# One-hot masks and per-query factors of a mixture of experts: spread over the partitions by DMA through DRAM instead of by TensorE

## The chip, the cores and the metric

The kernel runs on the 8 cores of one Trainium2 chip. Each core computes two of the 16 sequences and the cores exchange nothing. A time is that of the slowest core, in microseconds (us), for one execution. Engines are named as the profile names them: PE (TensorE, matrix products), DVE (VectorE), ACT (ScalarE), POOL (GpSimd), and SP, whose queue issues DMAs.

## The reference

A residual stream x of [16, 256, 128] goes through a half feed-forward step, an attention with a gated recurrence, a second half feed-forward step, a mixture of experts (`_L1_ffn_ref`), a gated linear attention (GLA), and the same mixture once more. The change touches the mixture:

```python
q = (x @ w_q).reshape(b, n, HEADS, DIM_HEAD).transpose(0, 2, 1, 3)      # 8 heads of 64
gates = jax.nn.sigmoid(x @ w_gate)                                      # per head, 8 experts
sel = jnp.argmax(gates, axis=-1)
gm = jax.nn.one_hot(sel, EXPERTS, dtype=x.dtype) * gates
values = jnp.einsum('bhne,ehdk,bnd->bhnk', gm, value_experts, x)
attn = jax.nn.softmax(causal(sim), axis=-1)
out = jnp.einsum('bhij,bhjk->bhik', attn, values)
out = jnp.einsum('bhne,ehkd,bhnk->bhnd', gm, output_experts, out)
return out.sum(axis=1)
```

For every head and token one of 8 experts is chosen. In the last product each token's 64 attention outputs per head go through the chosen expert's 64x128 matrix alone.

## The kernel before

Every core works through the mixture four times, runs r = 0 to 3: twice for each of its two sequences. 256 tokens are two tiles of 128, eight heads are four pairs p, and a pair fills the 128 partitions (2 x 64). A run has these parts, in the order in which PE takes them:

- **head**: for each pair the scores (`score_rows`, L1099, L1102), between them the values of all experts (`expert_values`, L1117 to L1119), from which DVE's `select` (L1272) takes those of the chosen expert. DVE finds row maxima (L1278), ACT takes exponentials (L1214).
- **probs**: the probabilities are turned (`turn_probs`, L1136), ACT copies them out (L1223), and `expert_values` and `select` go on for the other 8 steps. POOL's `weights` multiplies one-hot, gate and the reciprocal of the softmax sum into `picks`, with 64 columns (head, expert) of rounded values beside 64 of rests. `turn_picks` (L1125) transposes them at step 5 and ACT stores them as `picksT`.
- **weigh**: probabilities times values (L1148) into two PSUM banks, which ACT copies to `oT` (L1232). `oT` is a view of the buffer that the profile calls mixer_probs, as the first two `picked` buffers are of all_turned_place and the values of mixer_vaug.
- **out**: 16 steps g, each for a pair and two experts. `spread(g + 2)` (L1165) multiplies `picksT` with a constant 0/1 matrix `spread`, so that the weight of a (head, expert, token) stands on all 64 partitions of its head, in one of two PSUM banks. DVE multiplies that bank with `oT` into one of three `picked` buffers (L1302), and `expert_outputs(g)` (L1174) adds 8 matmuls' work to the accumulator bank. After step 15 DVE adds the accumulator to x (L1307).

The order on each engine is written out by hand. `beside` and `following` are generators of other stages, which are advanced at numbered points (AT_START 0, AT_HEAD 1, AT_PROBS 9, AT_WEIGH 17, AT_OUT 18 to 33). Beside run 0 go the other sequence's attention and its feed-forward step (L363, L398), beside run 1 and run 2 the GLA of a sequence (L1478 to L1490 on DVE, L1388 and L1393 on PE), beside run 3 nothing. `following` is the front of the next run: normalisation, gates and projections (L163 to L182 on DVE, L173 on POOL, L197, L992, L971 to L973 on PE, L1039 on POOL). In FRONT_AT its first PE and DVE steps stand at point 25, behind out step 7. All engines run in order, and wait for each other on semaphores. DVE's `Chain.link` waits for its own last instruction.

Of the kernel before, what the change touches and what calls it, by code (L numbers as in the profile page):

```python
# [26 lines left out]
P = 128  # L27
# [25 lines left out]
MOE_RUNS = 2 * B  # L53

# [155 lines left out]
def refine_root(dve, chain, s, z, n):  # L210
# [14 lines left out]
    "moe_masks": ("ident_bf", "mask_rows", "unit"),  # L225
# [69 lines left out]


def spread_pool(pool, k, s):

    pool.wait_ge(k.loaded["moe_masks"], 16)
    rows = k.w["unit"].rearrange("p (q j e) -> p q e j", j=2, e=NE)  # L300
    for p in range(PAIRS):
        ins = pool.tensor_copy(s.spread[:, p].rearrange("p e (j m) -> p e j m", j=2),
                               rows[:, p].unsqueeze(3).broadcast_to([P, NE, 2, EK]))
    ins.then_inc(s.spread_made, 1)
# [617 lines left out]
PICKS_AT = 5  # L922


def moe_stage(nc, k):
# [116 lines left out]
def moe_front_vector(dve, chain, k, s, r, at):  # L1042
# [23 lines left out]
    chain.link(dve.tensor_reduce(s.best[:], s.ranked[:], AX_X, ALU.max))  # L1066
    dve.tensor_tensor(s.onehot[:].rearrange("p t h e -> p (t h) e"), k.w["rank"], s.best[:].unsqueeze(2).broadcast_to(wide),
# [3 lines left out]
def moe_tensor(pe, k, s, r, beside, following):  # L1071
# [7 lines left out]
    def score_rows(p):  # L1079
# [5 lines left out]
        for h in pair:  # L1085

            if h >= 3:
                pe.wait_ge(s.exp_done, of(r, h - 2, EH))
            elif r and h < 2:
                pe.wait_ge(s.picked_ready, of(r, 0, SPREADS))  # L1090
            elif r:
                pe.wait_ge(s.x_done, r)
            elif h == 1:
                pe.wait_ge(s.gate_exp_ready, 1)
            bank = s_banks[h % 3]
            pe.matmul(bank[:, 0:P], w["ident_bf"], w["mask_rows"], start=True, stop=True)
            pe.matmul(bank[:, 2 * P:CAUSAL], w["ident_bf"], w["mask_rows"], start=False, stop=True, skip_group_check=True)
# [109 lines left out]
def moe_scalar(act, k, s, r, beside, following):  # L1207
    s_banks, e_banks = [k.bank[b] for b in S_BANKS], [k.bank[b] for b in E_BANKS]
    beside.until(AT_START)
    for h in range(EH):  # L1210
# [7 lines left out]
    for h in range(EH):  # L1218
# [20 lines left out]
def moe_pool(pool, k, s, r, beside, following):  # L1239


    def weights():
        wide = [P, TILES * EH, NE]
        whole = s.ranked[:].rearrange("p (t h) e -> p t (h e)", t=TILES)
        pool.wait_ge(s.coef_ready, r + 1)
        pool.tensor_tensor(s.coef[:], s.coef[:], s.top_gate[:], ALU.mult).then_inc(s.pool_step, 1)
        pool.wait_ge(s.pool_step, of(r, 1, 3))
        pool.tensor_tensor(s.ranked[:], s.onehot[:].rearrange("p t h e -> p (t h) e"),
                           s.coef[:].unsqueeze(2).broadcast_to(wide), ALU.mult).then_inc(s.pool_step, 1)
        pool.wait_ge(s.pool_step, of(r, 2, 3))  # L1250
        pool.tensor_copy(s.picks[:, :, 0, :], whole).then_inc(s.pool_step, 1)
        pool.wait_ge(s.pool_step, of(r, 3, 3))
        pool.tensor_tensor(s.picks[:, :, 1, :], whole, s.picks[:, :, 0, :].bitcast(F32), ALU.subtract).then_inc(s.picks_ready, 1)
# [242 lines left out]
def build(nc, dram, shapes, out):  # L1496
    k = Stage(nc, None, "all")
    with ExitStack() as stack, nc.Block() as block:
# [28 lines left out]
        k.clock_rows = k.sb("clock_rows", [P, T], mybir.dt.bfloat16)  # L1527
# [82 lines left out]
        def _(pool):  # L1610
# [130 lines left out]
```

## Time and profile before

| | us |
|---|---|
| median of 3 runs | 312.26 (311.44 to 322.56) |
| the profiled execution's own time | 312.92 |
| its span on the slowest core, 7 | 311.1 |
| spans of the other cores | 307.3 to 309.8 |

The span counts from the first to the last instruction of a core; 1.8 us of the execution's own time lie outside it. The profiled execution is 0.66 us above the median. Rows below are of core 7. In it, the out parts begin behind weigh at about 128.6, 184.2, 242.3 and 290.4 us.

### The profile page before, as it was taken

The page shows a single profiled execution, that of the slowest core. Times are in us where ns is not written, and L with a number is a line of the kernel's source. Part 1 is how long each engine was busy: PE and PEld are TensorE (multiplying, and loading weights), DVE is VectorE, ACT ScalarE, POOL GpSimd, SP SyncE. Part 2 cuts the span into 40 slices and gives each one's busy share as a digit, 9 for nine tenths or more (in the row PEclk, how much of TensorE's full clock was granted, in tenths as well). Part 3 has the DMA queues.
Part 4 walks back from the last instruction along what each step waited for, and adds up shares of the span by engine and source line. Part 5 has one row for each costly group of instructions (what it writes and reads, how often), then busy time and mean ns, then how long its engine had stood idle before and what let it go on. Part 6 is the DMA issues. An engine that isn't in the chain of part 4 may idle for free.

```text
span 311.1 us, 5257 instructions; the slowest of 8 cores (307.3 to 311.1 us)
## 1 busy us (share of the span) xinstructions
PE 279.7 (90%) x2049; PEld 215.9 (69%) x2049; DVE 206.9 (67%) x456; ACT 126.1 (41%) x360; POOL 65.5 (21%) x77
## 2 busy tenths in 40 slices
PE   6976697988688999899999889899998989999996
PEld 4555494435565568799867569896675879767896
DVE  2649779835353656664878977479698755787563
ACT  1164237461256776203259521304961313366100
POOL 4303019940160010100001450100054110001000
PEclk9599598599679999999999999999997999999999
DMA  7993000000000000000000000000000000000000
GB/s 135 353 319 136 0 2 0 1 2 0 0 3 0 2 1 2 0 0 2 2 1 1 2 0 2 0 2 0 0 4 0 0 2 0 19 0 1 2 2 17
DMA packets 2249, 7.91 MB, mean 25 GB/s; under 512 B 176, under 2 KB 1328, under 8 KB 1968
## 3 DMA queue, kind: packets, MB, share of 16 engines
q1 hardware_dynamic: 2224, 7.57, 8.0%
q8 instruction: 16, 0.26, 0.4%
q14 instruction: 9, 0.07, 0.1%
HBM read 7.31 MB, written 0.26 MB: 24 GB/s over the span
## 4 chain that ended last, share of the span: by engine, by line
PE 61%; DVE 23%; ACT 6%; issue 5%; DMA 2%; POOL 1%; SPq 0%; DVEq 0%; ACTq 0%
PE bank L1174 16%; DVE all_states L485 5%; PE bank L1165 5%; PE bank L1117 4%; DVE mixer_vaug L1272 4%; PE bank L813 3%; PE bank L1148 3%; PE bank L1119 3%; PE bank L1118 3%; DMA all_pack_ffn<-in_ffn 2%; PE bank L797 2%; PE bank L1136 2%; PE bank L190 2%; PE bank L1102 2%; PE bank L1099 2%
## 5 line engine op out<-in xcount | busy, mean ns | idle before, releaser
L1272 DVE COPY_PREDICATED mixer_vaug<-moe_onehot,bank 128x512 f32<-128x512 uint32 x64 | 45.3, 725 | 12.8 <-PE bank L1119 12.4
L1174 PE MATMUL bank<-all_pack_moe_o,all_turned_place 128*128 128x128 f32 x352 | 46.4, 275 | 0.0
L1174 PEld LDWEIGHTS bank<-all_pack_moe_o,all_turned_place 128*128 128x128 f32 x352 | 43.0, 191 | 0.0
L1302 DVE TENSOR_TENSOR all_turned_place<-bank,mixer_probs 128x512 f32<-128x512 f32 x44 | 29.7, 686 | 15.2 <-PE bank L1165 10.5
L1214 ACT ACTIVATE mixer_probs<-bank,moe_minus_max 128x128 f32<-128x128 f32 x64 | 26.1, 416 | 33.4 <-DVE moe_minus_max L1278 33.4
L190 PE MATMUL bank<-all_clock_rows 128*128 128x256 bf16 x203 | 33.7, 312 | 1.1 <-POOL all_clock_rows L238 1.1
L1117 PE MATMUL bank<-all_experts_high,moe_n_high 128*128 128x512 f32 x64 | 30.8, 481 | 3.8 <-DVE mixer_vaug L1272 3.8
L1165 PE MATMUL bank<-moe_picksT,moe_spread 128*128 128x256 f32 x128 | 30.0, 321 | 0.5
L1223 ACT ACTIVATE all_turned_place<-bank,moe_top_gate 128x256 f32<-128x256 f32 x64 | 23.4, 421 | 11.7 <-PE bank L1136 11.6
L190 PEld LDWEIGHTS bank<-all_clock_rows 128*128 128x128 bf16 x203 | 20.4, 110 | 10.7 <-issue 4.6
L485 DVE TENSOR_TENSOR_SCAN all_states<-all_decay,all_states 128x256 f32<-128x256 f32 x32 | 27.6, 904 | 0.0
L1118 PE MATMUL bank<-all_low_moe_v,moe_n_high 128*128 128x512 f32 x64 | 25.4, 397 | 0.0
L1119 PE MATMUL bank<-all_experts_high,moe_n_low 128*128 128x512 f32 x64 | 25.3, 396 | 0.0
L1278 DVE TENSOR_REDUCE moe_minus_max<-bank 128x1 f32<-128x128 f32 x64 | 18.4, 349 | 10.3 <-PE bank L1102 10.2
L173 POOL TENSOR_TENSOR all_rstd<-all_var_eps,all_minus_half 128x2 f32<-128x2 f32 x12 | 8.4, 700 | 77.2 <-DVE all_var_eps L168 77.1
L1165 PEld LDWEIGHTS bank<-moe_picksT,moe_spread 128*128 128x128 f32 x128 | 20.0, 195 | 3.7 <-DVE all_turned_place L1302 2.1
L1174 PE MATMUL bank<-all_pack_moe_o,moe_picked 128*128 128x128 f32 x160 | 21.1, 275 | 0.0
L1117 PEld LDWEIGHTS bank<-all_experts_high,moe_n_high 128*128 128x128 f32 x64 | 12.0, 188 | 11.9 <-DVE mixer_vaug L1272 7.4
L1302 DVE TENSOR_TENSOR moe_picked<-bank,mixer_probs 128x512 f32<-128x512 f32 x20 | 13.7, 687 | 9.2 <-PE bank L1165 9.1
L1174 PEld LDWEIGHTS bank<-all_pack_moe_o,moe_picked 128*128 128x128 f32 x160 | 19.5, 191 | 0.0
L494 POOL TENSOR_TENSOR all_prod<-all_states,all_qT 128x1024 f32<-128x1024 f32 x6 | 14.2, 2368 | 18.3 <-DVE all_states L485 18.3
L1136 PE MATMUL bank<-all_pack_ffn,mixer_probs 128*128 128x128 f32 x96 | 16.2, 277 | 1.0 <-ACT mixer_probs L1214 1.0
(218 smaller groups left out, 498.8 us busy)
## 6 DMA issues: line engine op xcount, KB each, us to landing
all_pack_moe_v<-in_moe_v SPq DMA_DIRECT2D x1, 2048.0 KB, 17.1
all_pack_moe_o<-in_moe_o SPq DMA_DIRECT2D x1, 2048.0 KB, 20.8
all_pack_mix_back<-in_mix_back SPq DMA_DIRECT2D x1, 640.0 KB, 9.6
all_pack_moe_front<-in_moe_front SPq DMA_DIRECT2D x1, 608.0 KB, 10.8
all_pack_mix_front<-in_mix_front SPq DMA_DIRECT2D x1, 581.5 KB, 8.3
all_pack_gla<-in_gla SPq DMA_DIRECT2D x1, 520.5 KB, 22.1
all_pack_ffn<-in_ffn SPq DMA_DIRECT2D x1, 355.0 KB, 6.8
all_x<-in_x SPq DMA_DIRECT2D x1, 256.0 KB, 3.5
```

The costliest lines, as they stand in the source:

```text
L190: pe.matmul(k.bank[bank][:, T:2 * T], k.clock_rows[:, 0:P], k.clock_rows[:], start=fresh, stop=True, skip_group_check=True)
L485: dve.tensor_tensor_scan(s.M[:, e, :], s.decay[:, n, :], s.kv[:, e, :], 0.0, ALU.mult, ALU.add).then_inc(s.scan_done, 1)
L1117: pe.matmul(out, high, k.experts_high[:, e, :], start=True, stop=False)
L1118: pe.matmul(out, high, k.experts_low[:, e, :], start=False, stop=False)
L1119: pe.matmul(out, low, k.experts_high[:, e, :], start=False, stop=True).then_inc(s.experts_ready, 1)
L1136: ins = pe.transpose(s_banks[h % 2][:, b * P:(b + 1) * P], s.probs[:, h, b * P:(b + 1) * P], w["ident"])
L1165: ins = pe.matmul(s_banks[g % 2][:, j * T:(j + 1) * T], s.spread[:, p, e + j, :], s.picksT[:], start=True, stop=True)
L1174: ins = pe.matmul(acc[:, t * C:(t + 1) * C], s.picked[g % 3][:, j, t * P:(t + 1) * P], w["moe_o"][:, p, e + j, :], start=(g == 0 and j == ...
L1214: ins = act.activation(s.probs[:, h, at], s_banks[h % 3][:, at], ACT.Exp, bias=s.minus_max[:, h, t:t + 1], accum_out=s.sums[:, t * EH + h: ...
L1223: ins = act.activation(s.probsT[:, h, at], s_banks[h % 2][:, at], ACT.Copy, scale=s.top_gate[:, t * EH + h:t * EH + h + 1])
L1272: dve.copy_predicated(s.values[:, t, :, :], s.onehot[:, t, :, e:e + 1].bitcast(U32).broadcast_to([P, EH, EK]), e_banks[j % 2][:, :].rearra ...
L1302: dve.tensor_tensor(s.picked[g % 3], s_banks[g % 2][:, :].rearrange("p (j t) -> p j t", t=T), s.oT[:, g // (NE // 2), :].unsqueeze(1).broa ...
```

## The change

The weights are no longer spread by PE. The one-hot (without gate or factor) is transposed by PE behind the first pair's scores (`turn_masks`, 2 matmuls), ACT copies it out as 64 rows of 256 bf16 values (`masksT`), and SP stores it in DRAM, waits, and issues 8 loads, one for each head, each of which reads the head's 8 rows (4 KB) 64 times, once for every partition: 2 MB in all, into `masks`. The factor (reciprocal of the sum times gate) is made by DVE, transposed by PE behind probs step 3 (`turn_coefs`), copied by ACT, stored by two DMAs and loaded by two, 256 KB each, in pieces of 1 KB (`coefs`). DVE multiplies the weigh banks with `coefs` into `oT`, in place of ACT's copies, at out steps 0 and 2; and it makes `picked` from `masks` and `oT`, both in SBUF. `spread`, `picks`, POOL's four steps and the constants `unit` and `spread` with their set-up on POOL (L302) are gone.

```diff
@@ -222,7 +223,7 @@
...
@@ -292,16 +293,6 @@
         ins = dve.tensor_scalar(k.l2_scale[:, 0, t, :], f.t3[:], ROOT_SCALE ** 0.5, None, ALU.mult)
     chain.link(ins)
     dve.tensor_scalar(k.exp_shift[:], k.exp_shift[:], -1.0, None, ALU.mult).then_inc(f.shift_ready, 1)
-
-
-def spread_pool(pool, k, s):
-
-    pool.wait_ge(k.loaded["moe_masks"], 16)
-    rows = k.w["unit"].rearrange("p (q j e) -> p q e j", j=2, e=NE)
-    for p in range(PAIRS):
-        ins = pool.tensor_copy(s.spread[:, p].rearrange("p e (j m) -> p e j m", j=2),
-                               rows[:, p].unsqueeze(3).broadcast_to([P, NE, 2, EK]))
-    ins.then_inc(s.spread_made, 1)
 
 
 def split_scalar(act, k, at):
...
-PICKS_AT = 5
+COEFS_AT = 3
...
-    s.picks = s.sb("picks", [P, TILES, 2, EH * NE], F32R)
-    s.picksT = s.sb("picksT", [P, T], F32R)
-    s.spread = s.sb("spread", [P, PAIRS, NE, P], F32R)
+    s.masksT = s.sb("masksT", [EH * NE, T], BF16)
+    s.coefsT = s.sb("coefsT", [TILES * EH, P])
+    s.masks = s.sb("masks", [P, PAIRS, NE, T], BF16)
+    s.coefs = s.sb("coefs", [P, PAIRS, T])
+    s.masks_out = nc.dram_tensor("masks_out", (EH * NE, T), BF16, kind="Internal").ap()
+    s.coefs_out = nc.dram_tensor("coefs_out", (EH, T), F32, kind="Internal").ap()
     s.coef = s.sb("coef", [P, TILES * EH])
...
     chain.link(dve.tensor_reduce(s.best[:], s.ranked[:], AX_X, ALU.max))
+    if r:
+        dve.wait_ge(s.masks_turned, r)
     dve.tensor_tensor(s.onehot[:].rearrange("p t h e -> p (t h) e"), k.w["rank"], s.best[:].unsqueeze(2).broadcast_to(wide),
                       ALU.is_equal).then_inc(s.onehot_ready, 1)
...
@@ -1087,7 +1083,7 @@
             if h >= 3:
                 pe.wait_ge(s.exp_done, of(r, h - 2, EH))
             elif r and h < 2:
-                pe.wait_ge(s.picked_ready, of(r, 0, SPREADS))
+                pe.wait_ge(s.probsT_ready, of(r, 0, EH))
...
-    def turn_picks():
-
-        pe.wait_ge(s.picks_ready, r + 1)
+    def turn_masks():
+
+        pe.wait_ge(s.onehot_ready, r + 1)
+        if r:
+            pe.wait_ge(s.x_done, r)
         for t in range(TILES):
-            ins = pe.transpose(s_banks[2][:, t * P:(t + 1) * P], s.picks[:, t].rearrange("p s m -> p (s m)").bitcast(F32),
-                               w["ident"])
-        ins.then_inc(s.picks_turned, 1)
+            ins = pe.transpose(s_banks[2][0:EH * NE, t * P:(t + 1) * P], s.onehot[:, t].rearrange("p h e -> p (h e)"), w["ident"])
+        ins.then_inc(s.masks_turned, 1)
+
+    def turn_coefs():
+
+        pe.wait_ge(s.coef_ready, r + 1)
+        pe.wait_ge(s.exp_done, of(r, EH, EH))
+        pe.transpose(s_banks[2][0:TILES * EH, T:T + P], s.coef[:], w["ident"]).then_inc(s.coefs_turned, 1)
...
-    def spread(g):
-
+    def expert_outputs(g):
 
         if g == 0:
-            pe.wait_ge(s.picksT_ready, r + 1)
-        if g < 2:
-            pe.wait_ge(s.probsT_ready, of(r, EH - 1 + g, EH))
-        else:
-            pe.wait_ge(s.picked_ready, of(r, g - 1, SPREADS))
-        p, e = g // (NE // 2), 2 * (g % (NE // 2))
-        for j in range(2):
-            ins = pe.matmul(s_banks[g % 2][:, j * T:(j + 1) * T], s.spread[:, p, e + j, :], s.picksT[:], start=True, stop=True)
-        ins.then_inc(s.spread_ready, 1)
-
-    def expert_outputs(g):
-
+            pe.wait_ge(s.coefsT_ready, r + 1)
         pe.wait_ge(s.picked_ready, of(r, g + 1, SPREADS))
         p, e = g // (NE // 2), 2 * (g % (NE // 2))
...
     for p in range(PAIRS):
+        if p == 1:
+            pe.wait_ge(s.masksT_ready, r + 1)
         score_rows(p)
+        if p == 0:
+            turn_masks()
         for h in (2 * p, 2 * p + 1):
             expert_values(h)
             beside.until(AT_HEAD + h)
     for h in range(EH):
         turn_probs(h)
         expert_values(EH + h)
-        if h == PICKS_AT:
-            turn_picks()
+        if h == COEFS_AT:
+            turn_coefs()
         beside.until(AT_PROBS + h)
     if r == 0:
         pe.wait_ge(k.loaded["moe_o"], 16)
-        pe.wait_ge(s.spread_made, 1)
-    spread(0)
-    spread(1)
     weigh()
     beside.until(AT_WEIGH)
     for g in range(SPREADS):
-        if g + 2 < SPREADS:
-            spread(g + 2)
         expert_outputs(g)
         beside.until(AT_OUT + g)
         following.until(AT_OUT + g)
...
     beside.until(AT_START)
+    act.wait_ge(s.masks_turned, r + 1)
+    if r:
+        act.wait_ge(s.masks_stored, 16 * r)
+    act.activation(s.masksT[:], s_banks[2][0:EH * NE, 0:T], ACT.Copy).then_inc(s.masksT_ready, 1)
...
-        if h == PICKS_AT:
-            act.wait_ge(s.picks_turned, r + 1)
-            act.activation(s.picksT[:], s_banks[2][:, 0:T], ACT.Copy).then_inc(s.picksT_ready, 1)
+        if h == COEFS_AT:
+            act.wait_ge(s.coefs_turned, r + 1)
+            if r:
+                act.wait_ge(s.coefs_stored, 32 * r)
+            act.activation(s.coefsT[:], s_banks[2][0:TILES * EH, T:T + P], ACT.Copy).then_inc(s.coefsT_ready, 1)
         beside.until(AT_PROBS + h)
-    for b in range(2):
-        act.wait_ge(s.o_ready, of(r, b + 1, 2))
-        act.activation(s.oT[:, 2 * b:2 * b + 2, :].rearrange("p g t -> p (g t)"), e_banks[b][:, :], ACT.Copy).then_inc(s.oT_ready, 1)
...
+def moe_pool(beside, following):
     for point in range(AT_START, AT_OUT + SPREADS):
         beside.until(point)
         following.until(point)
-        if point == AT_PROBS:
-            weights()
+
+
+def moe_sync(sp, k, s, r):
+
+    sp.wait_ge(s.masksT_ready, r + 1)
+    if r:
+        sp.wait_ge(s.masks_loaded, 16 * EH * r)
+    sp.dma_start(s.masks_out, s.masksT[:]).then_inc(s.masks_stored, 16)
+    sp.wait_ge(s.masks_stored, 16 * (r + 1))
+    if r:
+        sp.wait_ge(s.picked_ready, of(r, 0, SPREADS))
+    for h in range(EH):
+        sp.dma_start(s.masks[EK * (h % 2):EK * (h % 2 + 1), h // 2].rearrange("p e t -> p (e t)"),
+                     s.masks_out[NE * h:NE * (h + 1)].rearrange("e t -> (e t)").unsqueeze(0).broadcast_to([EK, NE * T])
+                     ).then_inc(s.masks_loaded, 16)
+    sp.wait_ge(s.coefsT_ready, r + 1)
+    if r:
+        sp.wait_ge(s.coefs_loaded, 32 * r)
+    for t in range(TILES):
+        sp.dma_start(s.coefs_out[:, t * P:(t + 1) * P], s.coefsT[EH * t:EH * (t + 1)]).then_inc(s.coefs_stored, 16)
+    sp.wait_ge(s.coefs_stored, 32 * (r + 1))
+    if r:
+        sp.wait_ge(s.oT_ready, of(r, 0, 2))
+    for j in range(2):
+        sp.dma_start(s.coefs[EK * j:EK * (j + 1)],
+                     s.coefs_out.rearrange("(p j) t -> j p t", j=2)[j].unsqueeze(0).broadcast_to([EK, PAIRS, T])
+                     ).then_inc(s.coefs_loaded, 16)
...
-            dve.reciprocal(s.coef[:], s.sums[:]).then_inc(s.coef_ready, 1)
+            chain.link(dve.reciprocal(s.coef[:], s.sums[:]))
+            dve.tensor_tensor(s.coef[:], s.coef[:], s.top_gate[:], ALU.mult).then_inc(s.coef_ready, 1)
...
-        if g % (SPREADS // 2) == 0:
-            dve.wait_ge(s.oT_ready, of(r, g // (SPREADS // 2) + 1, 2))
-        dve.wait_ge(s.spread_ready, of(r, g + 1, SPREADS))
+        if g in (0, 2):
+            b = g // 2
+            dve.wait_ge(s.coefs_loaded, 32 * (r + 1))
+            dve.wait_ge(s.o_ready, of(r, b + 1, 2))
+            dve.tensor_tensor(s.oT[:, 2 * b:2 * b + 2, :].rearrange("p g t -> p (g t)"), e_banks[b][:, :],
+                              s.coefs[:, 2 * b:2 * b + 2, :].rearrange("p g t -> p (g t)"), ALU.mult).then_inc(s.oT_ready, 1)
+            dve.wait_ge(s.oT_ready, of(r, b + 1, 2))
+        if g == 0:
+            dve.wait_ge(s.masks_loaded, 16 * EH * (r + 1))
         if of(r, g - 2, SPREADS) > 0:
             dve.wait_ge(s.picked_used, of(r, g - 2, SPREADS))
-        dve.tensor_tensor(s.picked[g % 3], s_banks[g % 2][:, :].rearrange("p (j t) -> p j t", t=T),
-                          s.oT[:, g // (NE // 2), :].unsqueeze(1).broadcast_to([P, 2, T]), ALU.mult).then_inc(s.picked_ready, 1)
+        p, e = g // (NE // 2), 2 * (g % (NE // 2))
+        dve.tensor_tensor(s.picked[g % 3], s.masks[:, p, e:e + 2, :],
+                          s.oT[:, p, :].unsqueeze(1).broadcast_to([P, 2, T]), ALU.mult).then_inc(s.picked_ready, 1)
...
-            for n in range(B):
-
-                sp.wait_ge(moe.x_done, of(1, n + 1, B))
-                sp.dma_start(out[n].rearrange("(t p) c -> p t c", p=P), seq(k, n)).then_inc(stored, 16)
+            for r in range(MOE_RUNS):
+                moe_sync(sp, k, moe, r)
+                if r >= MOE_RUNS - B:
+                    n = r - (MOE_RUNS - B)
+                    sp.wait_ge(moe.x_done, r + 1)
+                    sp.dma_start(out[n].rearrange("(t p) c -> p t c", p=P), seq(k, n)).then_inc(stored, 16)
...
             Beside(ffn_pool(pool, k, ffn, 2), moe_front_pool(pool, k, moe, 0, (0, 0))).until(END)
-            spread_pool(pool, k, moe)
```

On DVE, the first out steps of run 0, before (all_x<-all_x,bank is the feed-forward's addition, L398):

```order
L1302 TENSOR_TENSOR all_turned_place<-bank,mixer_probs 128x512 [waits moe_spread_ready,moe_oT_ready]
L1302 TENSOR_TENSOR all_turned_place<-bank,mixer_probs 128x512 [waits moe_spread_ready]
L1302 TENSOR_TENSOR moe_picked<-bank,mixer_probs 128x512 [waits moe_spread_ready]
L1302 TENSOR_TENSOR all_turned_place<-bank,mixer_probs 128x512 [waits moe_picked_used,moe_spread_ready]
L398 TENSOR_TENSOR all_x<-all_x,bank 128x256 [waits ffn_biased,ffn_y_ready]
L1302 TENSOR_TENSOR all_turned_place<-bank,mixer_probs 128x512 [waits moe_picked_used,moe_spread_ready]
```

And there now:

```order
L1305 TENSOR_TENSOR mixer_probs<-bank,moe_coefs 128x512 [waits moe_o_ready,moe_coefs_loaded]
L1313 TENSOR_TENSOR all_turned_place<-moe_masks,mixer_probs 128x512 [waits moe_masks_loaded,moe_oT_ready]
L1313 TENSOR_TENSOR all_turned_place<-moe_masks,mixer_probs 128x512
L1305 TENSOR_TENSOR mixer_probs<-bank,moe_coefs 128x512 [waits moe_o_ready,moe_coefs_loaded]
L1313 TENSOR_TENSOR moe_picked<-moe_masks,mixer_probs 128x512 [waits moe_oT_ready]
L1313 TENSOR_TENSOR all_turned_place<-moe_masks,mixer_probs 128x512 [waits moe_picked_used]
L389 TENSOR_TENSOR all_x<-all_x,bank 128x256 [waits ffn_biased,ffn_y_ready]
L1313 TENSOR_TENSOR all_turned_place<-moe_masks,mixer_probs 128x512 [waits moe_picked_used]
```

Two products with coefs have come in, each ahead of its pair's first picked product, and no picked product waits for PE's spread any more.

On PE, from the end of weigh in run 0, before (L1148 is weigh, L197 turns the feed-forward's normalised rows):

```order
L1148 MATMUL bank<-all_turned_place,mixer_vaug 64x128 x2
L1165 MATMUL bank<-moe_picksT,moe_spread 128x256 [waits moe_picked_ready]
L1165 MATMUL bank<-moe_picksT,moe_spread 128x256
L1174 MATMUL bank<-all_pack_moe_o,all_turned_place 128x128 [waits moe_picked_ready]
L1174 MATMUL bank<-all_pack_moe_o,all_turned_place 128x128 x3
L197 MATMUL bank<-all_pack_ffn,all_norm 128x128 [waits ffn_norm_ready]
```

And now:

```order
L1151 MATMUL bank<-all_turned_place,mixer_vaug 64x128 x2
L1165 MATMUL bank<-all_pack_moe_o,all_turned_place 128x128 [waits moe_picked_ready,moe_coefsT_ready]
L1165 MATMUL bank<-all_pack_moe_o,all_turned_place 128x128 x3
L198 MATMUL bank<-all_pack_ffn,all_norm 128x128 [waits ffn_norm_ready]
```

The two spread matmuls ahead of every step's outputs are gone (in the new file L1165 is `expert_outputs`). A row of four matmuls of f32 stands in the trace as eight.

On SP, one whole run of the new queue:

```order
L1243 DMA masks_out<-moe_masksT 64x256 [waits moe_masksT_ready]
L1248 DMA moe_masks<-masks_out 64x2048 [waits moe_masks_stored]
L1248 DMA moe_masks<-masks_out 64x2048 x7
L1255 DMA coefs_out<-moe_coefsT 8x128 [waits moe_coefsT_ready]
L1255 DMA coefs_out<-moe_coefsT 8x128
L1260 DMA moe_coefs<-coefs_out 64x4x256 [waits moe_coefs_stored]
L1260 DMA moe_coefs<-coefs_out 64x4x256
```

Before, SP issued nothing between the first loads and the two stores of the result.

## Rows read from the trace of the kernel before

**Rows 1.** The page: shares of the chain that ended last, by line.

```profile
PE bank L1174 16%; DVE all_states L485 5%; PE bank L1165 5%; PE bank L1117 4%; DVE mixer_vaug L1272 4%; PE bank L813 3%; PE bank L1148 3%; PE bank L1119 3%; PE bank L1118 3%; DMA all_pack_ffn<-in_ffn 2%; PE bank L797 2%; PE bank L1136 2%; PE bank L190 2%; PE bank L1102 2%; PE bank L1099 2%
```

**Rows 2.** The chain in run 3: start us, us, what.

```profile
282.23 0.23 PE bank L1119
...
284.50 0.22 PE bank L1125 x2
...
289.14 0.61 ACT mixer_probs L1232
...
289.77 0.70 DVE all_turned_place L1302
...
291.02 0.89 PE bank L1174 x8
291.91 0.24 PE bank L1165 x2
...
305.71 2.69 PE bank L1174 x24
```

**Rows 3.** The chain in run 0.

```profile
127.55 0.61 ACT mixer_probs L1232
...
136.04 0.69 DVE all_turned_place L1302
...
140.18 0.89 PE bank L1174 x8
...
141.47 0.17 PE bank L971
```

**Rows 4.** The chain in run 1.

```profile
185.17 0.89 PE bank L1174 x8
...
190.80 0.25 PE bank L1388 x2
...
198.44 0.17 PE bank L971
```

**Rows 5.** The timeline, runs 1 and 2: start us, us, engine, line [idle before <-releaser].

```profile
180.56 0.73 DVE L1272 COPY_PREDICATED mixer_vaug<-moe_onehot,bank 128x512 f32<-128x512 uint32 x1 [0.43 <-PE bank L1119]
...
182.20 1.75 DVE L1478 RECIPROCAL mixer_qk<-mixer_qk 128x256 f32<-128x256 f32 x1 [0.91 <-POOL mixer_qk L1449]
...
189.82 0.73 POOL L1460 TENSOR_TENSOR mixer_oT<-mixer_on,mixer_qk 128x256 f32<-128x256 f32 x1 [5.06 <-DVE mixer_on L1486]
...
196.14 0.41 PE L197 MATMUL bank<-all_pack_ffn,all_norm 128*128 128x128 f32 x2 [1.01 <-DVE all_norm L182]
...
241.73 1.29 DVE L1302 TENSOR_TENSOR all_turned_place<-bank,mixer_probs 128x512 f32<-128x512 f32 x2 [0.70 <-ACT mixer_probs L1232]
```

**Rows 6.** The page's slices (7.8 us each) and DMA issues with us to landing.

```profile
GB/s 135 353 319 136 0 2 0 1 2 0 0 3 0 2 1 2 0 0 2 2 1 1 2 0 2 0 2 0 0 4 0 0 2 0 19 0 1 2 2 17
...
all_pack_moe_o<-in_moe_o SPq DMA_DIRECT2D x1, 2048.0 KB, 20.8
...
all_x<-in_x SPq DMA_DIRECT2D x1, 256.0 KB, 3.5
out<-all_x SPq DMA_DIRECT2D x2, 128.0 KB, 1.9
```

**Rows 7.** The timeline of SP's queue, its first issue.

```profile
0.73 0.43 SPq L232 DMA_DIRECT2D all_x<-in_x  x1
```

**Rows 8.** The timeline around 92 us, and one later row of the same line.

```profile
89.17 4.05 POOL L302 CAST moe_spread<-all_pack_moe_masks 128x1024 fp32r<-128x1024 bf16 x4
...
92.35 1.00 DVE L1064 TENSOR_TENSOR moe_ranked<-moe_ranked,all_pack_moe_front 128x128 f32<-128x128 f32 x1
...
206.42 0.29 DVE L1064 TENSOR_TENSOR moe_ranked<-moe_ranked,all_pack_moe_front 128x128 f32<-128x128 f32 x1
```

**Rows 9.** Windows in run 2: busy time of the engines, granted clock, DMA share, GB/s.

```profile
236.00:237.00 1.00, 0.41 (x2) 0.31 (x3) 1.00 (x2) 0.21 (x1) 0.94 (x1) 0.92 0.00 0
237.00:238.00 1.00, 1.00 (x4) 0.81 (x3) 0.15 (x1) 0.00 (x0) 1.00 (x1) 0.50 0.00 0
```

More of the change, by code:

```diff
@@ L53 @@
 MOE_RUNS = 2 * B
+BF16 = mybir.dt.bfloat16
 AT_START, AT_HEAD = 0, 1
@@ L224 @@
     "moe_v": ("moe_v",),
-    "moe_masks": ("ident_bf", "mask_rows", "unit"),
+    "moe_masks": ("ident_bf", "mask_rows"),
     "moe_o": ("moe_o",),
@@ L946, in moe_stage @@
     s.sums = s.sb("sums", [P, TILES * EH])
-    s.picks = s.sb("picks", [P, TILES, 2, EH * NE], F32R)
-    s.picksT = s.sb("picksT", [P, T], F32R)
-    s.spread = s.sb("spread", [P, PAIRS, NE, P], F32R)
+    s.masksT = s.sb("masksT", [EH * NE, T], BF16)
[4 more added lines that the diff above has]
+    s.coefs_out = nc.dram_tensor("coefs_out", (EH, T), F32, kind="Internal").ap()
     s.coef = s.sb("coef", [P, TILES * EH])
-    (s.coef_ready, s.pool_step, s.nT_ready, s.q_psum, s.q_ready, s.k_psum, s.k_ready, s.logits_psum, s.gate_exp_ready,
+    (s.coef_ready, s.nT_ready, s.q_psum, s.q_ready, s.k_psum, s.k_ready, s.logits_psum, s.gate_exp_ready,
      s.onehot_ready, s.rows_ready, s.max_done, s.experts_ready, s.selected, s.exp_done, s.probs_turned, s.probsT_ready,
-     s.o_ready, s.oT_ready, s.spread_ready, s.picked_ready, s.picked_used, s.x_done, s.low_ready, s.picks_ready,
-     s.picks_turned, s.picksT_ready, s.spread_made) = s.sems(
-        "coef_ready", "pool_step", "nT_ready", "q_psum", "q_ready", "k_psum", "k_ready", "logits_psum", "gate_exp_ready",
+     s.o_ready, s.oT_ready, s.picked_ready, s.picked_used, s.x_done, s.low_ready, s.masks_turned, s.masksT_ready,
+     s.coefs_turned, s.coefsT_ready, s.masks_stored, s.coefs_stored, s.masks_loaded, s.coefs_loaded) = s.sems(
+        "coef_ready", "nT_ready", "q_psum", "q_ready", "k_psum", "k_ready", "logits_psum", "gate_exp_ready",
         "onehot_ready", "rows_ready", "max_done", "experts_ready", "selected", "exp_done", "probs_turned", "probsT_ready",
-        "o_ready", "oT_ready", "spread_ready", "picked_ready", "picked_used", "x_done", "low_ready", "picks_ready",
-        "picks_turned", "picksT_ready", "spread_made")
+        "o_ready", "oT_ready", "picked_ready", "picked_used", "x_done", "low_ready", "masks_turned", "masksT_ready",
+        "coefs_turned", "coefsT_ready", "masks_stored", "coefs_stored", "masks_loaded", "coefs_loaded")
     return s
@@ L1207, in moe_scalar @@
 def moe_scalar(act, k, s, r, beside, following):
-    s_banks, e_banks = [k.bank[b] for b in S_BANKS], [k.bank[b] for b in E_BANKS]
+    s_banks = [k.bank[b] for b in S_BANKS]
     beside.until(AT_START)
+    act.wait_ge(s.masks_turned, r + 1)
+    if r:
+        act.wait_ge(s.masks_stored, 16 * r)
+    act.activation(s.masksT[:], s_banks[2][0:EH * NE, 0:T], ACT.Copy).then_inc(s.masksT_ready, 1)
     for h in range(EH):
@@ L1236, in moe_scalar @@
         following.until(AT_OUT + g)
[L1239 to L1253, printed above, removed]
+def moe_pool(beside, following):
     for point in range(AT_START, AT_OUT + SPREADS):
@@ L1526, in build @@
                 at += size
-        k.clock_rows = k.sb("clock_rows", [P, T], mybir.dt.bfloat16)
+        k.clock_rows = k.sb("clock_rows", [P, T], BF16)
         k.minus_half = k.sb("minus_half", [P, TILES])
@@ L1622, in _ @@
                 following = Beside(moe_front_pool(pool, k, moe, r + 1, FRONT_AT["pool"])) if r + 1 < MOE_RUNS else nothing
-                moe_pool(pool, k, moe, r, beside, following)
+                moe_pool(beside, following)
                 beside.until(END)
@@ L1716 @@
     w["mask_rows"] = np.where(i[None, :] > i[:, None], MASKED, 0.0).astype(bf)
-    w["unit"] = np.tile(np.eye(EH * NE, dtype=bf), (2, 1))
     w["rank"] = np.broadcast_to(NE - np.arange(NE, dtype=np.float32), (P, TILES * EH, NE))
```

## Prediction

> **What bounds the kernel now.** I read the page's chain by line first: the line with the largest share is L1174, the expert outputs, with 16%, and L1165, the spreading that the change removes, has 5% [rows 1], some 15 us of 311. The question is how much of these 15 us comes off the end. For that I read the chain in the four out parts, one by one.
>
> In run 3, with nothing beside it, PE goes without a pause from 291.02 us: 0.24 us of spreading and 0.89 us of outputs in turn [rows 2]. From 291.91 to 305.71 us stand 13 spreads and 12 outputs, and 13.80 - 12 x 0.89 = 3.12 us is 0.24 for each spread. DVE's product, 0.70 us [rows 2], is shorter than PE's step of 1.13 and would still be shorter than 0.89.
>
> In runs 0 to 2 the chain leaves PE in the middle of the out part: DVE's product of step 7, statistics, POOL's power and the normalisation of the next front, from 136.04 us in run 0, before PE can go on, and out step 8 starts at 140.18 [rows 3]. In run 1 PE stood 1.01 us ahead of the front's transposes, and GLA's steps lie in the chain too [rows 4, 5]. There a faster PE waits for DVE.
>
> Ahead of weigh, the first two spreads gain nothing: the last `select` ran 0.73 us after waiting for PE's expert values and weigh waits for it [rows 5], with spreads 0 and 1 inside that time. So of 16 spreads a run at most 14 count.
>
> **Run 3, the term that is best known.** The banks of weigh are ready at 289.14 us, ACT copies for 0.61, DVE multiplies for 0.70, and the first outputs start at 291.02 after a spread [rows 2]. Now DVE makes `oT` (one PSUM and one SBUF operand, as the old product, so 0.70), waits for itself, makes the first product, 0.70 again (both operands now in SBUF; bounded from both sides below), with some 0.04 us a hand-over: 289.14 + 0.70 + 0.04 + 0.70 + 0.04 = 290.62, a gain of 0.40. The 13 spreads behind it give 3.12. Against that, the second `oT` product stands ahead of product 2 on DVE: product 2 ends at 290.58 + 4 hand-overs and 0.65 + 0.70 + 0.70, about 292.7, while PE has done outputs 0 and 1 at 290.62 + 1.78 = 292.40: 0.3 lost. Turning the masks costs two matmuls, 0.22 as the two of L1125 [rows 2], which go; the factors need one more, 0.11. Sum of run 3: -0.40 - 3.12 + 0.30 + 0.11 = **-3.1**.
>
> **The factors' trip through DRAM in run 3.** PE ends expert step 11 at 282.46 us [rows 2], 0.2 later with the masks turned. Turning, hand-over and a copy on ACT: I estimate 0.5, so about 283.2. SP issues two stores at 0.43 each [rows 7]; the second starts at 283.65 and lands 1.9 later, by the store of 128 KB [rows 6], at 285.55. Two loads: issues at 285.6 and 286.05, and the second lands 3.5 later if it is as the load of x, also 256 KB [rows 6]: 289.55. DVE wants them at 289.25: a wait of 0.3. Bounds: if a load takes as short as the 1.9 of the store, nothing; if as long as twice the row of x (pieces of 1 KB, eight cores), 3.5 more. I take 0.3. Behind DVE's wait stand its own products alone, and PE with them. In runs 0 to 2 the same trip has over 2 us more, as each step of the probs part there holds other stages' work beside it. Run 3: **-2.8**.
>
> **The masks' trip.** In run 3 they leave for SP near 268.9 us, are stored by about 271, and 8 issues at 0.43 take 3.4. 2 MB at the 353 GB/s that a slice of the loading shows [rows 6] is 5.9 us, so about 279 to 280; by the slowest row for 2 MB, 20.8 us from issue to landing, which stood behind others in the queue, 292 [rows 6]. DVE wants them at 289.9. Cost zero, with an upper bound of 2; in run 0 the cover is 29 us, in runs 1 and 2 some 30. No row reads one address 64 times; that is a rival below.
>
> **Run 0.** Banks ready at 127.55 [rows 3], first outputs at 129.05. PE then has five outputs (4.45), the feed-forward's two matmul groups (0.22 and about 0.45) and about 0.3 of waits for DVE until step 4 is done, 134.5. Product 7 may then start, but DVE, which came out of the feed-forward's addition at about 133.0, has four products in a row to make: product 7 at 134.95 instead of 136.04. From there the chain is DVE's and POOL's own as before: 4.14 us from product 7 to outputs 8, of which the spread and its hand-over were about 0.45; so outputs 8 at 134.95 + 3.69 = 138.64, not 140.18. The first projection, held by POOL's rests, moves from 141.47 [rows 3] to about 140.05: -1.4. Behind it PE has no waits and five spreads go: -1.2. With +0.11 as above: **-2.5**.
>
> **Runs 1 and 2.** In run 1 DVE is in GLA's reciprocal, 182.20 to 183.95 [rows 5], when the banks come ready, and ACT's copy used to run beside it. Now `oT` follows it on DVE, 0.70 + 0.70: first outputs at 185.43 instead of 185.17 [rows 4]. GLA's chain (reduction, roots, L1460 on POOL) then reaches PE's L1388 at 191.45 instead of 190.80 [rows 4]. PE catches up with the fewer spreads, and the front's first projection is at 198.5 instead of 198.44 [rows 4]: nothing gained so far. Five spreads behind it: -1.2. The factor's multiplication is now on DVE, linked to the reciprocal, in a part where DVE sets the chain: 0.29 for 128 columns bounds it from above [rows 8], and I take 0.28 with the link. Run 1: +0.05 - 1.18 + 0.28 = **-0.85**. In run 2 the reciprocal is over when the banks are ready, and the first product waits 0.70 for ACT alone [rows 5]; that makes the GLA chain 0.2 earlier: **-1.1**.
>
> **Sum.** -2.8 - 2.5 - 0.85 - 1.1 = -7.25. On the profiled execution's own 312.92 that is 305.7; it lies 0.66 over the median, and from the median it would be 305.0. I predict **305.3 us**, a ratio of 0.978. So of 128 spread matmuls' 15 us I expect half. Work at nothing: ACT's mask copy (ACT waits for DVE at the head of a run), the removal of POOL's steps and of its set-up (not on the chain), the two DMA queues.
>
> **Bounds of the unknown product.** A product with a bf16 and a f32 operand in SBUF has no row. The nearest are 0.29 for 128 columns with both in SBUF, and 1.00 for the same while POOL cast in SBUF [rows 8]. The first scales to 0.69 for 512 columns, so 0.70; a quicker one would only help where DVE holds the chain, 0.1 a product, under 1 us in all. The second is the next rival.
>
> **Rival 1: DVE and POOL get in each other's way.** L1064 took 1.00 us instead of 0.29 when POOL's casts ran, 4.05 us for four [rows 8]. In the out parts of runs 1 and 2 POOL's L1460, 0.73 us and on the chain to L1388, is started by a DVE result behind which a product stands at once [rows 5]. If that product comes first and holds POOL up, L1388 is 0.65 later in each, and half the same again may happen at the front's L1039: 1.3 to 2 us back, 306.9. The Trainium skill, page "SBUF — State Buffer", section "Who interferes with whom", states this as a rule that speaks against the change: an instruction of VectorE with two SBUF inputs contends with one of GpSimd that reads SBUF, and whichever comes second blocks for the whole of it. The old product had one operand in PSUM, so by that rule it was free of it. The row of 1.00 us agrees.
>
> **Rival 2: the DMAs are late in run 3 only.** Eight cores move 2.5 MB each a run. With the upper bounds, factors 3.5 late, or masks 2 late and factors behind them, run 3 gains nothing: about 309.
>
> **Rival 3, slower: the repeated read.** Each load reads the same 4 KB 64 times, from all 16 DMA engines and eight cores. If one place of DRAM serves that slowly, the 8 loads, which have 19 us in run 3 and 28 to 30 in the others, come late. The gain is used up at 26 us for the eight; at 35 us run 3 waits 16 and the others about 7 each, some 340 us. Against it: the loads at the start reach 353 GB/s [rows 6], though from ordinary addresses. For it: nothing in the trace, which has no such read.
>
> **Rival 4: PE's clock.** At 236 to 237 us PE was busy 0.41 of 1 us, and from 237 the granted clock was 0.50, the 1.2 GHz level [rows 9]. The new kernel has waits of 0.7 to 1.7 us at step 7 and at L1388. If the clock falls there for 3 us a run, outputs take 1.78 instead of 0.89: about 1.5 us a run, 4.5 in all, 310. Against it: the wait of 1.01 us in run 1 [rows 5] was followed by outputs at the full 0.89.
>
> **That it does not do what it says:** DVE might set the pace of the whole out part. 18 products of 0.70 are 12.6 us, against PE's 14.2 of outputs; in runs 1 and 2 with GLA's and the front's work DVE comes near. That is in the terms above already.
>
> **How the numbers follow.** The forecast, 303.5 to 306.5: 0.45. Rival 1, 306 to 308: 0.16. Rival 2, around 309: 0.14. Rival 4, around 310: 0.07. Rival 3, over 318: 0.13. Better than forecast, below 303.5 (the waits at step 7 do not come): 0.05. 2% of 312.26, about what a measurement of this kernel can tell from no change, is 6.2 us, so the line is at 306.0. Faster: 0.05 + 0.35 = 0.42 with a little of rival 1; slower 0.15; the same 0.43. Range: 302 to 313, which leaves out rival 3.
>
> **What would show it.** No L1165 rows of spreading; run 3's outputs 0.89 apart with no pause but 0.3 at step 2; PE idle 0.5 to 1 us ahead of the next front's transposes in runs 0 to 2; in run 1 L1388 at the same distance from weigh or later. Right for the DMAs: DVE's wait for coefs_loaded in run 3 under 1 us and none for masks_loaded. I would be wrong if `oT` starts late in all runs, or if products take over 0.8 us.

## The result, and the profile after

The changed kernel takes 307.69 us (median of 4 executions, 307.34 to 319.01). Against the kernel before the ratio is **0.986, with a 95% interval of 0.982 to 0.990**: 1.4% less, some 4.3 us of 312.26. By the bound of 2% this counts as the same, though it lies clear of the noise. Two of the four executions of before (322.56 and 322.72 us) and one of the new kernel (319.01) ran in the chip's slower state, so the ratio uses the others alone: 311.44 and 312.26 against 307.34, 307.46 and 307.91.

I had predicted 305.3 us, 7 us less. The right direction, and a little over half of the size.

The page of the profiled execution (307.34 us; the slowest core is now core 4):

```profile
span 305.5 us, 5038 instructions; the slowest of 8 cores (303.1 to 305.5 us)
PE 264.6 (87%) x1925; PEld 200.9 (66%) x1925; DVE 212.8 (70%) x468; ACT 122.4 (40%) x356; POOL 56.9 (19%) x57
...
PE 57%; DVE 24%; ACT 6%; issue 6%; POOL 5%; DMA 2%; SPq 0%; DVEq 0%; POOLq 0%; ACTq 0%
PE bank L1165 14%; PE bank L191 6%; DVE all_states L476 4%; PE bank L1113 4%; PE bank L804 3%; DVE mixer_vaug L1275 3%; PE bank L1115 3%; PE bank L1114 3%; DVE all_turned_place L1313 3%; PE bank L788 2%; PE bank L1098 2%; DVE all_norm L183 2%; PE bank L1095 2%; PE bank L965 2%; DMA moe_coefs<-coefs_out 2%
```

The line of the spreading matmuls, L1165 of before with 5% of the chain [rows 1], is gone; L1165 of this file is the expert outputs. New among the largest shares are `all_turned_place L1313`, the picked products, and `DMA moe_coefs<-coefs_out`, the load of the factors. POOL, which had 1% of the chain before, has 5%.

**The gain by part and core.** From the timelines of all eight cores in both executions I took three times for each run: from its first mask matmul to weigh's first matmul (s to w), from there to the first expert outputs (w to o), and from there to the end of DVE's addition to x (o to x). Such differences do not depend on how a core came out of the first 95 us. A run's first mask matmul starts 0.62 us before the addition of the run ahead ends, in both kernels, so the sums of the runs can be added. Means over the cores in us, with the single cores where they differ:

| | s to w | w to o | o to x | sum against before |
|---|---|---|---|---|
| run 0 before | 28.77 | 3.28 | 22.98 | |
| run 0 after | 29.01 | 3.19 | 21.15 | -1.7 |
| run 1 before | 29.71 | 3.66 | 24.22 | |
| run 1 after | 29.74 | 4.20 (4.1, core 7: 4.9) | 24.34 (23.5 or 24.6) | +0.7 |
| run 2 before | 30.15 (core 5: 29.75) | 4.29 (4.3 to 4.5, core 5: 3.66) | 24.21 | |
| run 2 after | 30.13 | 4.38 (4.17, cores 3 and 5: 5.0) | 23.92 (23.5 or 24.6) | -0.2 |
| run 3 before | 20.82 | 3.29 | 17.99 | |
| run 3 after | 20.70 | 3.74 (3.4 to 4.3) | 15.07 | -2.6 |

The four sums give -3.8 us, against 4.3 by the ratio. The mean span of the eight cores fell by 4.5 us between the two profiled executions; the other 0.7 of it lies ahead of s in run 0, where the cores are spread over 2 to 4 us in either kernel, and whether it belongs to the change stays open. The slowest cores of the two are 5.6 us apart. So the gain behind s comes out of runs 0 and 3, and the two runs beside GLA together lose 0.5.

**Run 3.** The chain of the slowest core from the load of the factors on: start us, us, what.

```profile
281.53 5.07 DMA moe_coefs<-coefs_out
...
286.62 0.70 DVE mixer_probs L1305
...
287.35 0.70 DVE all_turned_place L1313
...
288.19 14.62 PE bank L1165 x128
```

After the factors have landed, PE runs 128 matmuls in one piece of 14.62 us. The same stretch of before, from 291.02 us to the end of the last 24 matmuls, was 17.4 us, with 13 spreads in it [rows 2]. Ahead of it stands a wait that did not exist. From the timeline (SPq is SP's queue; in brackets the idle time and what ended it):

```profile
279.03 0.27 ACT L1224 ACTIVATE moe_coefsT<-bank 16x128 f32<-16x128 f32 x1
...
279.32 0.61 SPq L1255 DMA_DIRECT2D coefs_out<-moe_coefsT  x2
...
280.88 1.27 SPq L1260 DMA_DIRECT2D moe_coefs<-coefs_out  x2
...
286.62 0.69 DVE L1305 TENSOR_TENSOR mixer_probs<-bank,moe_coefs 128x512 f32<-128x512 f32 x1 [2.78 <-DMA moe_coefs<-coefs_out]
```

The 2.78 us are not all lost, as weigh was running for a part of them. How long w to o is without that wait shows in run 0, where DVE waits for PE's banks and not for the factors. Core 4, and below it the first outputs of run 3 before:

```profile
123.37 2.82 PE L1151 MATMUL bank<-all_turned_place,mixer_vaug 128*64 128x256 f32 x32 [1.35 <-DVE mixer_vaug L1275]
...
125.00 0.69 DVE L1305 TENSOR_TENSOR mixer_probs<-bank,moe_coefs 128x512 f32<-128x512 f32 x1 [0.96 <-PE bank L1151]
...
126.56 1.13 PE L1165 MATMUL bank<-all_pack_moe_o,all_turned_place 128*128 128x128 f32 x8 [0.37 <-DVE all_turned_place L1313]
```

```profile
290.86 1.05 PE L1174 MATMUL bank<-all_pack_moe_o,all_turned_place 128*128 128x128 f32 x8
```

From weigh's first matmul to `oT` are 1.63 us, from there to the first outputs 1.56: 3.19 in all. In run 3 w to o is 3.38 to 4.29, so the factors cost 0.2 to 1.1 us by core, 0.54 in the mean and most on core 4.

**Run 0.** The chain:

```profile
126.56 1.13 PE bank L1165 x8
...
132.45 0.69 DVE all_turned_place L1313
...
135.59 0.42 PE bank L198 x2
...
136.78 1.07 POOL moe_n_low L1033
...
137.89 0.38 PE bank L965
```

It leaves PE at DVE's product of step 7, now at 132.45, 5.9 us behind the first outputs, as it did at 136.04 [rows 3]. POOL's subtraction L1033 has come onto it. Before, PE was still busy with L992 when POOL was done, and the chain reached the first projection through PE; now PE waits 0.24 us for POOL:

```profile
137.89 0.38 PE L965 MATMUL bank<-moe_n_high,all_query_high 128*128 128x256 f32 x1 [0.24 <-POOL moe_n_low L1033]
```

**Run 1.** The chain between weigh and the front's first projection:

```profile
179.33 0.64 DVE mixer_probs L1305
...
185.32 0.43 DVE mixer_on L1497
...
185.82 1.11 POOL mixer_oT L1471
...
186.97 0.44 PE bank L1399 x2
...
192.78 1.87 PE bank L1165 x8
```

PE is hardly in it up to 186.97; DVE carries the chain from weigh to GLA's L1399, and PE has 0.74 us of idle time there and 1.25 ahead of L198. The eight output matmuls at 192.78 take 1.87 us, not 0.89 (the clock, below). What happened to PE without the clock shows on core 3; above it the rows of before, core 7:

```profile
190.63 0.41 PE L1388 MATMUL bank<-all_pack_ffn,mixer_oT 128*128 128x128 f32 x2
...
198.25 0.36 PE L971 MATMUL bank<-moe_n_high,all_query_high 128*128 128x256 f32 x1
```

```profile
186.51 0.44 PE L1399 MATMUL bank<-all_pack_ffn,mixer_oT 128*128 128x128 f32 x2 [0.74 <-POOL mixer_oT L1471]
...
191.82 0.41 PE L198 MATMUL bank<-all_pack_ffn,all_norm 128*128 128x128 f32 x2 [1.26 <-DVE all_norm L183]
...
194.12 0.38 PE L965 MATMUL bank<-moe_n_high,all_query_high 128*128 128x256 f32 x1 [0.24 <-POOL moe_n_low L1033]
```

Weigh started at 181.35 before and at 176.35 on core 3. Taken from there to the ends of the rows, GLA's two matmuls (L1388, now L1399) are 0.91 us later than before, the transposes (L197, now L198) 0.68 and the first projection 0.89. The transposes themselves are 0.4 long in both.

### The profile page after: what moved, and what is told of

It reads as the page before. It is cut to its first block, busy times and chain, and to the rows that moved or that the text cites. A ratio compares the mean times of both kernels' runs of the same rounds, so it can differ in the third digit from the quotient of the medians.

```text
span 305.5 us, 5038 instructions; the slowest of 8 cores (303.1 to 305.5 us)
## 1 busy us (share of the span) xinstructions
PE 264.6 (87%) x1925; PEld 200.9 (66%) x1925; DVE 212.8 (70%) x468; ACT 122.4 (40%) x356; POOL 56.9 (19%) x57
## 4 chain that ended last, share of the span: by engine, by line
PE 57%; DVE 24%; ACT 6%; issue 6%; POOL 5%; DMA 2%; SPq 0%; DVEq 0%; POOLq 0%; ACTq 0%
PE bank L1165 14%; PE bank L191 6%; DVE all_states L476 4%; PE bank L1113 4%; PE bank L804 3%; DVE mixer_vaug L1275 3%; PE bank L1115 3%; PE bank L1114 3%; DVE all_turned_place L1313 3%; PE bank L788 2%; PE bank L1098 2%; DVE all_norm L183 2%; PE bank L1095 2%; PE bank L965 2%; DMA moe_coefs<-coefs_out 2%
## 5 line engine op out<-in xcount | busy, mean ns | idle before, releaser
L1165 PE MATMUL bank<-all_pack_moe_o,all_turned_place 128*128 128x128 f32 x352 | 45.5, 277 | 4.2 <-DVE all_turned_place L1313 4.0
L1165 PEld LDWEIGHTS bank<-all_pack_moe_o,all_turned_place 128*128 128x128 f32 x352 | 41.9, 192 | 6.5 <-issue 4.7
L1313 DVE TENSOR_TENSOR all_turned_place<-moe_masks,mixer_probs 128x512 f32<-128x512 bf16 x44 | 30.7, 715 | 11.2 <-PE bank L1165 10.9
L1165 PE MATMUL bank<-all_pack_moe_o,moe_picked 128*128 128x128 f32 x160 | 23.1, 291 | 0.3
L1165 PEld LDWEIGHTS bank<-all_pack_moe_o,moe_picked 128*128 128x128 f32 x160 | 20.9, 204 | 1.0 <-DVE moe_picked L1313 1.0
L1313 DVE TENSOR_TENSOR moe_picked<-moe_masks,mixer_probs 128x512 f32<-128x512 bf16 x20 | 14.2, 709 | 3.0 <-PE bank L1165 2.3
L1139 PEld LDWEIGHTS bank<-all_pack_ffn,mixer_probs 128*128 128x128 f32 x96 | 11.5, 141 | 5.9 <-ACT mixer_probs L1208 1.8
L1151 PE MATMUL bank<-all_turned_place,mixer_vaug 128*64 128x256 f32 (+1 forms) x128 | 11.3, 329 | 3.8 <-DVE mixer_vaug L1275 3.8
```

What stands on the lines that cost most here:

```text
L1139: ins = pe.transpose(s_banks[h % 2][:, b * P:(b + 1) * P], s.probs[:, h, b * P:(b + 1) * P], w["ident"])
L1165: ins = pe.matmul(acc[:, t * C:(t + 1) * C], s.picked[g % 3][:, j, t * P:(t + 1) * P], w["moe_o"][:, p, e + j, :], start=(g == 0 and j == ...
L1313: dve.tensor_tensor(s.picked[g % 3], s.masks[:, p, e:e + 2, :], s.oT[:, p, :].unsqueeze(1).broadcast_to([P, 2, T]), ALU.mult).then_inc(s.p ...
```

## The experiments

No kernel besides these two was run, so that no cause below rests on one being taken away by itself. What stands in their place are comparisons inside the two profiled executions: the same instruction with and without a neighbour, and cores that took the same program through the same place in two ways. Each is told with what it can and cannot show.

**Does POOL wait for DVE's new products?** The two POOL instructions that run in the out parts have the same form in both kernels. Before, L1460 took 0.73 us [rows 5] and the four of L1039 likewise, although products stood beside them too. The products around L1460 at 189.82:

```profile
189.66 0.68 DVE L1302 TENSOR_TENSOR moe_picked<-bank,mixer_probs 128x512 f32<-128x512 f32 x1
...
190.26 0.68 DVE L1302 TENSOR_TENSOR all_turned_place<-bank,mixer_probs 128x512 f32<-128x512 f32 x1
```

In the timeline after, the counterparts:

```profile
85.66 0.72 POOL L1033 TENSOR_TENSOR moe_n_low<-all_nT,moe_n_high 128x256 fp32r<-128x256 f32 x1 [1.91 <-ACT all_nT L1014]
...
136.78 1.06 POOL L1033 TENSOR_TENSOR moe_n_low<-all_nT,moe_n_high 128x256 fp32r<-128x256 f32 x1 [1.97 <-ACT all_nT L1014]
...
137.30 1.08 DVE L1313 TENSOR_TENSOR moe_picked<-moe_masks,mixer_probs 128x512 f32<-128x512 bf16 x1
...
185.66 0.68 DVE L1313 TENSOR_TENSOR moe_picked<-moe_masks,mixer_probs 128x512 f32<-128x512 bf16 x1
...
185.82 1.10 POOL L1471 TENSOR_TENSOR mixer_oT<-mixer_on,mixer_qk 128x256 f32<-128x256 f32 x1 [5.59 <-DVE mixer_on L1497]
...
186.26 1.21 DVE L1313 TENSOR_TENSOR all_turned_place<-moe_masks,mixer_probs 128x512 f32<-128x512 bf16 x1
```

The first L1033, in a front with no product on DVE beside it, takes 0.72 as before. The other three, beside products, take 1.05 or 1.06, and both of L1471 take 1.10, on all eight cores. And a product that starts while POOL works is long, 1.08 and 1.21 in place of 0.69. Both sides lose, in turns: POOL starts inside a product and ends 0.33 to 0.37 late, and the next product ends 0.4 to 0.5 late. So products beside POOL cost nothing before and cost both sides now, and what changed in them is their first operand, which was f32 in a PSUM bank and is bf16 in SBUF. Which of the two does it is not shown: that would need the product read from PSUM once more, or f32 masks.

The casts of L302, which the change takes away, give a second comparison. Beside them, before, DVE's L1056, L1063 and L1064 took 0.50 to 0.80, 0.69, and 0.29 or about 1.00 us by core; the same three instructions now take 0.23, 0.29 and 0.29 on every core. They do not lie on the chain.

The Trainium skill, page "SBUF — State Buffer", section "Who interferes with whom", states as a rule what I gave as rival 1, an exclusive lock between VectorE with two SBUF inputs and GpSimd reading SBUF. The direction agrees, the size does not quite. By that rule the later one blocks for the whole of the earlier instruction, which for L1471, starting 0.16 us into a product of 0.68, would be 0.52 us; it lost 0.37.

**Does the clock cost the 1.1 us between 23.5 and 24.6?** In run 1, o to x is 24.6 or 24.7 us on cores 0, 1, 2, 4, 6 and 7, and 23.5 on cores 3 and 5; in run 2 it is 24.6 on cores 0, 4 and 6. Windows over one such core and one other, columns as in [rows 9]. Core 4:

```profile
190.00:192.00 2.00, 1.02 (x8) 0.83 (x8) 1.09 (x7) 0.00 (x0) 0.72 (x1) 1.00 0.00 0
192.00:194.00 2.00, 1.63 (x8) 1.42 (x9) 1.93 (x4) 0.66 (x2) 0.54 (x1) 0.76 0.00 0
194.00:196.00 2.00, 2.00 (x12) 2.00 (x11) 0.69 (x1) 0.28 (x1) 0.52 (x1) 0.50 0.03 8
196.00:198.00 2.00, 2.00 (x17) 2.00 (x17) 0.00 (x0) 1.16 (x2) 0.00 (x0) 0.89 0.00 0
```

Core 3, at the same place of its run:

```profile
190.00:192.00 2.00, 0.74 (x8) 0.57 (x6) 1.13 (x5) 0.00 (x0) 0.72 (x1) 1.00 0.00 0
192.00:194.00 2.00, 1.78 (x14) 1.41 (x12) 1.95 (x4) 0.74 (x3) 0.99 (x1) 1.00 0.00 0
194.00:196.00 2.00, 1.88 (x16) 1.89 (x17) 0.61 (x1) 0.96 (x3) 0.06 (x1) 1.00 0.04 8
196.00:198.00 2.00, 2.00 (x20) 2.00 (x19) 1.24 (x3) 0.99 (x2) 0.00 (x0) 1.00 0.00 0
```

PE was idle for 1.25 us ahead of L198 on core 4 and for 1.26 on core 3. On core 4 the granted clock then went to 0.50, the 1.2 GHz level, for some 3 us; on core 3 it stayed at 1.00. The cores whose windows show the fall are the ones with 24.6 or more, in run 1 six of eight and in run 2 three of eight, without an exception. So the price, 1.1 us, is shown. That the waits set it off is argued: before, the same wait was 1.01 us [rows 5] and no core's o to x differed. Why one core falls and its neighbour does not stays open. Core 7 in run 1 and cores 3 and 5 in run 2 have 0.8 us more in w to o, and on all three the clock was at 0.50 there too; on core 7 it fell from 175.6 us, behind a stretch in which PE was busy for 0.78 of 1.6 us.

The kernel before had paid for the clock as well. In its run 2 seven cores were at 0.50 around the start of weigh [rows 9], and s to x was 58.8 us on them against 57.6 on core 5, which was not: 1.2 us. Cores that kept the full clock can be compared with each other. In run 1 s to x is 57.3 us on cores 3 and 5 against 57.6 before, 0.3 less. In run 2 it is 57.8 on cores 1, 2 and 7 against 57.6 on core 5 before, 0.2 more. So in the means the clock costs 1.0 us in run 1, where it had cost nothing, and 0.65 in run 2, where it had cost 1.06.

**Do the masks' transfers disturb anyone?** The windows under them in run 3 on core 4:

```profile
271.00:276.00 5.00, 4.92 (x32) 3.28 (x31) 4.10 (x10) 3.87 (x18) 0.00 (x0) 1.00 1.05 233
276.00:281.00 5.00, 5.00 (x32) 4.08 (x31) 3.83 (x7) 3.81 (x11) 0.00 (x0) 1.00 0.32 70
281.00:287.00 6.00, 4.91 (x45) 3.43 (x43) 2.58 (x4) 1.58 (x5) 0.00 (x0) 1.00 0.44 89
```

The DMA engines are full from 271 to 276 us and PE and DVE work on as before; s to w of run 3 is 20.7 us against 20.8, with the turning of the masks in it. No engine waits for masks_loaded in any run. The traffic has no price here beyond its own wait. The last row is the factors' load.

## Why the prediction was partly wrong

**What bounds the kernel: right.** PE in run 3, DVE and POOL in the middle of the out parts of runs 0 to 2, the first two spreads hidden. That is why removing 15 us of PE work gives 4.

**Run 3: the large term right, the small one mis-sized.** Behind the first outputs I predicted -3.12 + 0.30, and o to x went from 17.99 to 15.07, -2.92. Against the 3.12 of the 13 spreads that leaves 0.2 for the stall at the second `oT` product, where I had 0.3. Ahead of the first outputs I predicted -0.40; run 0, where nothing else waits, shows -0.09. The first outputs of before start at 290.86 in the timeline, and the 291.02 of [rows 2] is only where the chain's piece behind the spread begins. The hand-over from DVE's product to PE takes 0.14 us, not the 0.04 that I took.

**The factors' trip: mis-sized too.** Predicted a wait of 0.3; it is 0.2 to 1.1 by core, 0.54 in the mean. From the end of ACT's copy at 279.31 to the first load at 280.88 it is 1.6 us, where I had 2.4. The load is the miss. I took 3.5 us to landing, from the load of x of the same size; on core 4 the second load's last bytes came 5.07 us after 281.53, on the others 4.2 to 4.6. The two loads move 89 GB/s in that window. Whether the pieces of 1 KB, the repeated reading of one place or the second load in the queue makes it slow stays open; the bound of 7 us that I kept holds it. With 0.12 less in s to w, run 3 came to -2.6 against -2.8.

**Run 0: right in kind, 0.8 short in size.** Predicted -2.5, measured -1.7. The tail behind the first projection gave back what I had said: 10.62 us to x before, 9.44 after, which is the 1.2 of the five spreads. From weigh's first matmul to the end of the projection's first it is 14.90 us instead of 15.66, so 0.8 less and not 1.4. Of the difference, 0.19 is a misreading: 141.47 of [rows 3] is a piece of the chain, and the timeline has the projection of before at 141.28. I had written that POOL held it there; it was PE's own L992. POOL holds it now, for 0.24, because L1033 is 0.33 longer. Some 0.1 is the term ahead of the first outputs, as in run 3. Another 0.13 is in s to w, 0.24 where I had 0.11 for the two turns.

**Runs 1 and 2: the step that failed.** Predicted -0.85 and -1.1; measured +0.7 and -0.2. What failed is "PE catches up with the fewer spreads, and the front's first projection is at 198.5 instead of 198.44", a delay of 0.05 us. On core 3, which kept the full clock, the projection came 0.89 us later than before. GLA's matmuls were to be 0.65 later and were 0.91: DVE's part of the way was 0.54 later, and L1471 took 0.37 longer, for which the sum had no term. From there to the transposes PE caught up 0.23, one spread. DVE and POOL set the rest of that stretch, so the other spreads only made PE's wait longer, 1.26 us in place of 1.01. From the transposes to the projection PE caught up nothing and lost 0.21, as it waits 0.24 for L1033. Behind the projection five spreads were gone, as predicted: 10.61 us to x before, 9.44 after. The factor's multiplication, for which I had 0.28, does not show in run 1: s to w rose by 0.03.

For run 2 I had read that the reciprocal is over when the banks are ready, on core 7 and at the lower clock of [rows 9]. At the full clock, on core 5 before and on six cores after, DVE comes out of the reciprocal with the banks already waiting, and w to o is 4.17 us against 3.66, as in run 1. There the 0.2 that I gave back for it was not to be had, and s to w is 0.38 longer than on core 5 before.

The lower clock comes on top. It is 1.0 us of run 1's miss, and in run 2 it went the other way, 0.4 less than before, which covers part of the delay.

**The rivals.** Rival 1, DVE and POOL, happened besides the forecast, at 0.33 to 0.37 us a time in place of 0.65. Rival 4, the clock, happened in two of four runs, at 1.1 us and not 1.5, on some cores. Rival 2 happened for the factors at a fraction of its 3.5, and not for the masks. I treated them as alternatives to the forecast, each with its own chance; they are small costs that can all be there at once. Rival 3, the slow repeated read, did not come in its harmful form. By run, the forecast missed 0.8, 1.55, 0.9 and 0.2 us, 3.4 together: -7.25 against -3.8. I gave 0.43 to no change over 2% and 0.42 to faster, and the point was put beyond that line, because costs of one sign stood beside the sum and not in it. That the measured time lies within the range says nothing for the sum.

## What to carry to other kernels

When work is taken from the busiest engine, go through the chain and count only the stretches in which that engine carries it; elsewhere its saved time turns into waits, and here a lower clock followed such a wait on some of the cores. Before reading a row as the rule, look whether its core had the full clock there. When an operand moves from PSUM to SBUF, look at what GpSimd does at the same time. Rivals that cost a little each and do not exclude one another belong in the sum and not beside it.

## What the runs showed of the hardware that I had not expected

Loads of 256 KB that read 4 KB of DRAM 64 times moved 233 GB/s with the 16 DMA engines' share at 1.05, against 353 GB/s in a slice of the first loads [rows 6]. That is slower by a third, but far from the case that I feared. One load landed 3.5 to 7.7 us after its issue, 5.9 in the middle. And of seven cores that ran run 1 alike to within 0.03 us from its first mask matmul to its first outputs, five were granted the lower clock behind an idle time of 1.25 or 1.26 us and two were not.
